# Self-attention block on one core: probabilities turned by VectorE block transposes and block transfers instead of TensorE transposes

### What is the reference?

```python
def _L0_conv_ref(x, Wq, bq, Wk, bk, Wv, bv, rel_h, rel_w):
    B, C, W, H = (32, 256, 32, 32)
    b, c, w, h = x.shape
    n = w * h
    xf = x.reshape(b, c, n)
    q = jnp.einsum('oc,bcn->bon', Wq, xf) + bq[None, :, None]
    k = jnp.einsum('oc,bcn->bon', Wk, xf) + bk[None, :, None]
    v = jnp.einsum('oc,bcn->bon', Wv, xf) + bv[None, :, None]
    content_content = jnp.einsum('bci,bcj->bij', q, k)
    rel = (rel_h + rel_w).reshape(c, n)
    content_position = jnp.einsum('cp,bcj->bpj', rel, q)
    attention = jax.nn.softmax(content_content + content_position, axis=-1)
    out = jnp.einsum('bcj,bij->bci', v, attention)
    return out.reshape(b, c, w, h)
...
x = x + _L0_conv_ref(_gn(x), ...)      # _gn: group norm over 16 groups, no scale
```

### What does the change do?

TensorE's transposes and their uses of the stage banks are gone. VectorE transposes a tile in 32x32 blocks within SBUF, and for every pair of tiles 16 DMAs on SyncE's queue carry the blocks to their partitions, in runs of 64 elements. ScalarE scales the probabilities in place of VectorE and makes the high part of two key tiles at a time (128x1024) from what has landed; GpSimd makes the low part, in order with its group norm work. Each value product is one step later, and the parts have two buffers. A score tile takes its rows in another order, so that a pair fills its runs; the u products and the bias are laid out for it. The load of the next image moves to ScalarE's queue and GpSimd's and VectorE's centring to step 2.

```diff
-MIDDLE = {0: [("u", 2)], 1: [("u", 3), ("v", 0), MEAN], 2: [("v", 1)], 3: [("v", 2), VAR],
-          4: [("v", 3)], 5: [("u", 0)], 6: [("u", 1)], 7: []}
+MIDDLE = {0: [("u", 2)], 1: [("u", 3), MEAN], 2: [("v", 0)], 3: [("v", 1), VAR],
+          4: [("v", 2)], 5: [("u", 0)], 6: [("u", 1)], 7: [("v", 3)]}
...
+    Q32 = 32
+    QUADS = P // Q32
+    MOVES = QUADS * QUADS * 16
+    PAIRS = T // 2
+    UNITS = T
...
+        blocks = sb("blocks", [P, 2, T, QUADS, 2 * Q32])
+        pt_raw = sb("pt_raw", [P, 2, T, HALF])
...
+            def move_pair(b, m):
+                h, slot = m // 2, m % 2
+                sp.wait_ge(turned, b * T + 2 * m + 2)
+                for i in range(QUADS):
+                    at = slice(i * P + slot * 2 * Q32, i * P + (slot + 1) * 2 * Q32)
+                    for j in range(QUADS):
+                        sp.dma_start(pt_raw[j * Q32:(j + 1) * Q32, h, :, at],
+                                     blocks[i * Q32:(i + 1) * Q32, slot, :, j, :]).then_inc(moved[m], 16)
...
+            def batch(b, first=False):
+                move_pair(b, 0)
                 if not first:
+                    store(b - 1, 0)
+                move_pair(b, 1)
+                if not first:
+                    load_resid(b, 0)
+                move_pair(b, 2)
+                if not first:
+                    store(b - 1, 1)
+                move_pair(b, 3)
+                if not first:
+                    load_resid(b, 1)
...
             def value_product(b, s, part_of):
-                quarter, h = (s + 3) % 4, 0 if s in (0, 5, 6, 7) else 1
+                n, quarter = b * UNITS + s - 6, (s - 6) % 4
+                slot = s % 2
...
+                pe.wait_ge(pt_lo_done, n + 1)
...
                 for s in range(STEPS):
                     score_tile(b, z, s, first)
-                    if not first or s > 0:
-                        turn_tile(b, s, part_of)
-                    if not first or s >= 5:
+                    if not first or s >= 6:
                         value_product(b, s, part_of)
...
+            def turned_high(b, s):
+                n, slot = b * UNITS + s - 5, (s - 5) % 2
+                h, quarter = (0 if s in (0, 5, 6, 7) else 1), (s - 5) % 4
+                if quarter == 0:
+                    landed = (b + 1 if s == 5 else b) * MOVES
+                    act.wait_ge(moved[2 * h], landed)
+                    act.wait_ge(moved[2 * h + 1], landed)
+                if not isinstance(n, int) or n >= 2:
+                    act.wait_ge(pv_done, n - 1)
+                act.activation(pt_hi[:, slot], pt_raw[:, h, 2 * quarter:2 * quarter + 2, :], ACT.Copy).then_inc(pt_hi_done, 1)
...
+            def normalise(b, s):
+                act.wait_ge(inv_done, b * T + s + 1)
+                act.activation(probs[:, s % 2, :], probs[:, s % 2, :], ACT.Copy,
+                               scale=row_inv[:, s % 2:s % 2 + 1]).then_inc(normed, 1)
...
                 for s in range(STEPS):
-                    if not first or s > 0:
-                        turned_high(b, s, part_of)
+                    if not first or s >= 5:
+                        turned_high(b, s)
+                    if s == 6 and load:
+                        load_x(b + 2)
                     exponent(b, s, first)
-                    if s == 2 and not last:
-                        square(b + 1)
+                    normalise(b, s)
                     for kind, c in SLOTS[part_of][s]:
...
+                    if s == 2 and not last:
+                        square(b + 1)
...
+            def turn(b, s, first):
+                m, slot = s // 2, (s // 2) % 2
+                if s % 2 == 0 and (not first or m >= 2):
+                    dve.wait_ge(moved[(m + 2) % PAIRS], (b + 1 if m >= 2 else b) * MOVES)
+                if s % TH == 1 and not first:
+                    dve.wait_ge(pt_lo_done, b * UNITS + s - 5)
+                dve.wait_ge(normed, b * T + s + 1)
+                at = slice((s % 2) * Q32, (s % 2 + 1) * Q32)
+                dve.transpose(blocks[:, slot].rearrange("p t j r -> p (t j) r")[:, :, at],
+                              probs[:, s % 2, :].rearrange("p (j r) -> p j r", r=Q32)).then_inc(turned, 1)
...
                     row_max(b, s)
-                    if not first or s > 0:
-                        turned_low(b, s, part_of)
-                    normalise(b, s)
-                    if not first and s in (0, 4):
+                    invert(b, s)
+                    if not first and s in (1, 5):
                         finish(b - 1, s // 4)
+                    if s == 2 and not last:
+                        centre(b + 1, 0, stage_use(b, MEAN, part_of))
+                    turn(b, s, first)
...
+            def turned_low(b, s):
+                n, slot = b * UNITS + s - 5, (s - 5) % 2
+                h, quarter = (0 if s in (0, 5, 6, 7) else 1), (s - 5) % 4
+                pool.wait_ge(pt_hi_done, n + 1)
+                pool.tensor_tensor(pt_lo[:, slot], pt_raw[:, h, 2 * quarter:2 * quarter + 2, :], pt_hi[:, slot].bitcast(F32),
+                                   ALU.subtract).then_inc(pt_lo_done, 1)
...
             def batch(b, z, part_of="middle"):
...
+                for s in range(STEPS):
+                    if not first or s >= 5:
+                        turned_low(b, s)
+                    if s < 2:
+                        u_low(b, s + 2)
+                    if s == 2 and not last:
+                        centre(b + 1, stage_use(b, MEAN, part_of))
+                    if s == 3 and not last:
+                        scale_z(b + 1, stage_use(b, VAR, part_of))
+                    if s == 4 and not last:
+                        z_low(b + 1, (z + 1) % 2)
+                    if s in (5, 6) and not last:
+                        u_low(b + 1, s - 5)
```

More of the change, by code:

```diff
@@ L43, with in_order @@
 NEXT = [MEAN, VAR, ("u", 0), ("u", 1)]
-MIDDLE = {0: [("u", 2)], 1: [("u", 3), ("v", 0), MEAN], 2: [("v", 1)], 3: [("v", 2), VAR],
-          4: [("v", 3)], 5: [("u", 0)], 6: [("u", 1)], 7: []}
+MIDDLE = {0: [("u", 2)], 1: [("u", 3), MEAN], 2: [("v", 0)], 3: [("v", 1), VAR],
+          4: [("v", 2)], 5: [("u", 0)], 6: [("u", 1)], 7: [("v", 3)]}
 AHEAD = [*NEXT, ("v", 0), ("v", 1)]
-SLOTS = {"first": {**MIDDLE, 1: [("u", 3), MEAN], 2: [("v", 2)], 3: [VAR]}, "middle": MIDDLE,
+SLOTS = {"first": {**MIDDLE, 2: [], 3: [VAR]}, "middle": MIDDLE,
          "last": {s: [use for use in uses if use not in NEXT] for s, uses in MIDDLE.items()}}
[L52 to L59, removed]
+def in_order(slots):
+    return [use for s in range(STEPS) for use in slots[s]]
+USES = {"ahead": AHEAD, **{part: in_order(slots) for part, slots in SLOTS.items()}}
 PER_BATCH = len(USES["middle"])
@@ L71, in stage_use @@
         return len(AHEAD) + n
-    if part == "tail":
-        n -= len(NEXT)
     return b * PER_BATCH + BEYOND + n
@@ L87, in attention_block @@
     assert KC == 2 and T == STEPS and HALF == Q and B % 2 == 0
-    assert PER_BATCH % 2 == 0 and all(len(uses) % 2 == 0 for uses in USES.values())
+    assert all(len(uses) % 2 == 0 for uses in USES.values())
     x_dram = x.rearrange("b (k p) w h -> b p k (w h)", p=P)
@@ L107, in attention_block @@
         v_lo = sb("v_lo", [P, T, C], F32R)
-        pt_hi = sb("pt_hi", [P, 2, T, HALF], F32R)
-        pt_lo = sb("pt_lo", [P, 2, T, HALF], F32R)
+        pt_hi = sb("pt_hi", [P, 2, 2, HALF], F32R)
+        pt_lo = sb("pt_lo", [P, 2, 2, HALF], F32R)
         at_hi = sb("at_hi", [P, KC, C], F32R)
@@ L176, in attention_block @@
         inv_done = sem("inv_done")
-        probs_ready = sem("probs_ready")
+        normed = sem("normed")
         turned = sem("turned")
+        moved = [sem(f"moved{m}") for m in range(PAIRS)]
         pt_hi_done = sem("pt_hi_done")
+        pt_lo_done = sem("pt_lo_done")
         pv_done = sem("pv_done")
@@ L193, in over_positions, with by_tile @@
             return stat.unsqueeze(1).unsqueeze(3).to_broadcast([P, W, GROUPS, H // GROUPS])
+        def by_tile(ap):
+            return ap.rearrange("p (i s r) -> p s i r", s=TH, r=Q32)
         def whole(ap):
@@ L212, in store, with load_resid @@
                 sp.dma_start(out_dram[b, :, :, h * HALF:(h + 1) * HALF], resid[:, h]).then_inc(stored[h], 16)
[L214 to L221, removed]
-                if not first:
-                    for h in range(2):
-                        store(b - 1, h)
-                        sp.dma_start(resid[:, h], x_dram[b, :, :, h * HALF:(h + 1) * HALF]).then_inc(resid_in[h], 16)
+            def load_resid(b, h):
+                sp.wait_ge(stored[h], b * 16)
+                sp.dma_start(resid[:, h], x_dram[b, :, :, h * HALF:(h + 1) * HALF]).then_inc(resid_in[h], 16)
+            def batch(b, first=False):
+                move_pair(b, 0)
+                if not first:
+                    store(b - 1, 0)
[8 more added lines that the diff above has]
+                    load_resid(b, 1)
             batch(0, first=True)
```

(129 more changed lines are left out.)

### What does the profiler show before the change?

One profiled execution on the slowest core, in us unless ns is written; L12 is line 12 of the kernel. 1 busy time (PEld: TensorE's weight loads), 2 busy tenths in 40 slices (PEclk: granted clock), 3 DMA queues, 4 the chain that ended last, 5 costly groups with the idle time before them and its releaser, 6 DMA issues.

```text
span 2038.8 us, 29480 instructions
## 1 busy us (share of the span) xinstructions
PE 2009.9 (99%) x10652; PEld 1715.9 (84%) x10652; DVE 1364.5 (67%) x1868; ACT 843.0 (41%) x1411; POOL 580.6 (28%) x291
## 2 busy tenths in 40 slices
PE   6999999999999999999999999999999999999998
PEld 5788888888888888888888888888888888888887
DVE  6667666667667676666676666766666766666654
ACT  3444443444344443434443444434444434444432
POOL 2233223233232332232331323322233313233210
PEclk8999999999999999999999999999999999999999
DMA  2111011111111110111111111101111011111011
GB/s 79 42 42 63 28 55 62 41 61 42 40 62 62 41 62 21 62 62 41 62 40 42 62 54 49 62 21 62 62 41 62 32 51 62 51 51 60 22 41 42
DMA packets 45488, 101.75 MB, mean 50 GB/s; under 512 B 3744, under 2 KB 4512, under 8 KB 45472
## 3 DMA queue, kind: packets, MB, share of 16 engines
q1 hardware_dynamic: 43536, 100.67, 14.6%
q10 hardware_dynamic: 1936, 0.85, 0.2%
HBM read 67.96 MB, written 33.55 MB: 50 GB/s over the span
## 4 chain that ended last, share of the span: by engine, by line
PE 97%; DVE 1%; ACT 0%; DMA 0%; ACTq 0%; POOL 0%; issue 0%; DVEq 0%
PE scores L320 34%; PE sums L352 11%; PE sums L351 11%; PE sums L353 11%; PE stage L332 11%; PE stage L305 3%; PE stage L304 3%; PE stage L303 3%; PE stage L291 3%; PE stage L293 3%; PE stage L292 3%; PE stage L277 0%; DMA rel_sb<-in_L_conv_rel_w 0%; PE sums L363 0%; PE scores L246 0%; PE sums L365 0%
## 5 line engine op out<-in xcount | busy, mean ns | idle before, releaser
L462 ACT ACTIVATE pt_hi<-stage 128x512 fp32r<-128x512 f32 x512 | 278.4, 596 | 587.7 <-PE stage L332 587.7
L592 DVE TENSOR_REDUCE neg_max<-scores 128x1 f32<-128x1024 f32 x256 | 312.8, 1222 | 278.4 <-PE scores L320 278.4
L703 POOL TENSOR_TENSOR u_lo<-u_sum,u_hi 128x512 fp32r<-128x512 f32 x126 | 163.3, 1296 | 940.9 <-ACT u_hi L444 940.9
L351 PE MATMUL sums<-pt_hi,v_hi 128*128 128x512 f32 x1008 | 413.9, 411 | 0.0
L352 PE MATMUL sums<-pt_lo,v_hi 128*128 128x512 f32 x1008 | 393.6, 390 | 0.0
L353 PE MATMUL sums<-pt_hi,v_lo 128*128 128x512 f32 x1008 | 393.1, 390 | 0.0
L586 DVE TENSOR_TENSOR pt_lo<-stage,pt_hi 128x512 fp32r<-128x512 f32 x512 | 327.1, 680 | 0.1
L320 PE MATMUL scores<-z_hi,u_hi 128*128 128x512 f32 x1024 | 322.7, 396 | 0.0
L320 PE MATMUL scores<-z_lo,u_hi 128*128 128x512 f32 x1024 | 317.9, 392 | 0.0
L320 PE MATMUL scores<-z_hi,u_lo 128*128 128x512 f32 x1024 | 317.2, 391 | 0.0
L470 ACT ACTIVATE probs<-scores,neg_max 128x1024 f32<-128x1024 f32 x256 | 286.9, 1121 | 21.7 <-DVE neg_max L592 21.7
(11 more groups left out here) (64 smaller groups left out, 2394.4 us busy)
## 6 DMA issues: line engine op xcount, KB each, us to landing
front<-in_x SPq DMA_DIRECT2D x32, 1024.0 KB, 6.7
resid<-in_x SPq DMA_DIRECT2D x64, 512.0 KB, 3.8
out<-resid SPq DMA_DIRECT2D x63, 512.0 KB, 2.8
out<-resid SPq DMA_DIRECT2D x2, 256.0 KB, 2.1
wq_sb<-in_L_conv_Wq ACTq DMA_DIRECT2D x1, 256.0 KB, 6.1
wk_sb<-in_L_conv_Wk ACTq DMA_DIRECT2D x1, 256.0 KB, 7.8
wv_sb<-in_L_conv_Wv ACTq DMA_DIRECT2D x1, 256.0 KB, 9.6
bq_sb<-in_L_conv_bq ACTq DMA_DIRECT2D x2, 0.5 KB, 8.9
```

The lines of the kernel that those rows point to most:

```text
L351: pe.matmul(sums[:, c, :], v_hi[:, j, w], pt_hi[:, h, j, :], start=(j == 0), stop=False)
L462: act.activation(pt_hi[:, t // TH, 4 * q:4 * q + 4, at], bank_of(("turn", s, q), part_of)[:].rearrange("p (j i) -> p j i", j=4), ACT.Copy) ...
L592: dve.tensor_reduce(neg_max[:, s % 2:s % 2 + 1], scores[s % 2][:], AX.X, ALU.max, negate=True).then_inc(max_done, 1)
L703: pool.tensor_tensor(u_lo[:, m, at], u_sum[:, c % 2, :], u_hi[:, m, at].bitcast(F32), ALU.subtract).then_inc(u_ready, 1)
```

### How long did it take before?

| what | before |
|---|---|
| median time, 3 runs | 2042.51 us (2041.02 to 2044.08) |
| span of the profiled execution | 2038.8 us |
| busy TensorE / VectorE / ScalarE / GpSimd | 99% / 67% / 41% / 28% |
| DMA, mean | 50 GB/s |
| one batch (three periods of L688: 932.6 to 1119.9 us) | 62.4 us |
| granted TensorE clock, mean | 0.997 |
| L592 row maximum, VectorE, 128x1024 | 1222 ns |
| L470 exponent, ScalarE, 128x1024, and its sum's reading | 1121 and 206 ns |
| L599 scaling, VectorE, 128x1024 | 833 ns |
| L586 low part of turned probabilities, VectorE, 128x512 | 680 ns |
| L435 copy of 128x1024 in SBUF, ScalarE | 1052 ns |
| L703 subtraction of 128x512 in SBUF, GpSimd | 1296 ns |
| L607 adding the residual, VectorE, 2 per half | 742 ns |

### Did it help?

The edit cost 7.8% of the run time.

The changed kernel takes 2200.43 us (median of 4 runs, 2198.25 to 2200.68) against 2041.76 us before: a ratio of 1.0778, 95% interval 1.0763 to 1.0793. It is 159 us slower.

What follows compares the result with a forecast made beforehand. TensorE, 99% busy, bounds the kernel before; after, the way around the transposes decides: 31 batches of +0.7 us and 10 us at the end give 2074 us. Predicted 2070 us, range 1940 to 2200.

Steps and rivals of the forecast that it cites:

- What TensorE saves: TensorE's transposes, 7.0 us of a 62.4 us batch, go with no other work added, so TensorE alone allows 55.4 us.
- Where the saving goes: The saving turns into TensorE's wait before the product of step 5, at +0.7 us a batch.
- the length of that loop: From a batch's last scores through moves, ScalarE, GpSimd, VectorE and back to TensorE: about 64 us, against a 62.4 us batch.
- overlaps: Allowance on the summed hops of a batch: about 64 us becomes 62 to 65 us.
- TensorE's part: TensorE's product, u, and the scores and products of steps 6 and 7 at the end of the sum: 13 us.
- The landing: A pair's 16 DMAs, 4096 packets at some 34 ns over 16 engines: 10 us from transpose to landing.
- The low part on the loop: GpSimd's low part, 2.5 us, in order behind centring and behind power and scaling.
- The tail: After the last scores of the kernel, moves and low parts add 10 us at the end.
- One had the moves land in 7 us: Moves land in 7 us and hops overlap: loop 59 us, kernel about 1945 us; faster was given 0.36.
- The other, packets of 60 ns: Packets of the moves take 60 ns, a pair needs 17 us, kernel 2200 us or more; slower was given 0.59.

### Why was the prediction wrong?

The prediction was 2070 us, between 1940 and 2200, slower at 0.59. The direction was the likelier one forecast; the time came out just above the range.

**What TensorE saves: right.** The prediction took 7.0 us a batch off TensorE for the transposes, leaving 55.4; a stretch of four steps without a wait took 27.7 us, which is 55.4 for eight.

**Where the saving goes: right in kind.** The prediction drew one loop through the batches (moves, ScalarE's high part, GpSimd's low part and centring, squares, variance, scaling, another low part, the product of step 5) and had TensorE wait there. It does, 5.2 us a batch. The main cause of the slower kernel is this loop, in which each batch makes TensorE wait 7.7 us, and slows its clock for another 3.8, against 7.0 saved: 4.5 us more in each batch, and 15.1 us more after the last scores. Two parts of the change carry it. With the low parts moved from GpSimd to VectorE the kernel took 2071.1 us, with 4 DMAs instead of 16 for a pair (without the shift between partitions, so not a usable kernel) 2119.7, and with both 1937.5, against 2200.4 changed and 2041 before. The low parts on GpSimd are the larger part, 129 us alone; neither alone accounts for the loss, because removing one leaves TensorE waiting on what is left of the loop.

**The failed step: the length of that loop.** "About 64 us, with overlaps 62 to 65" became +0.7 us a batch in the sum, a batch of 63.1 us; it measures 66.9, +4.5. The terms as they are written add up to 64.9. One round of the changed kernel, from the product of step 5 at 1009.27 us to the same product 67.2 us later, can be read piece by piece:

| piece of the loop, us | predicted | measured |
|---|---|---|
| softmax and transpose of the last scores | 5.5 | 5.1 |
| moves, transpose to landing | 10 | 12.1 |
| high part and softmax of step 1, adding the residual, u | 8.5 | 6.1 |
| high part, low part, centring | 7 | 6.9 |
| squares and their sum | 4.4 | 4.3 |
| softmax, transpose and variance of step 3 | 6.5 | 5.8 |
| power, scaling, low part | 10 | 10.5 |
| TensorE: product of step 5 to the last scores | 13 | 16.3 |
| sum | 64.9 | 67.1 |

Each piece begins when the one before it has ended, so the 1.8 us taken off for overlaps did not come. That is one half of the 3.8 us that were missing; the rest (2.2 us in this round, which is 0.3 longer than the mean) is terms that were too small, less what others had too much:

- TensorE's part measures 16.3 us instead of 13. The slow clock, which the prediction left out, is 2.4 of it: the product of step 5 takes 5.1 us after the wait instead of 2.7. The other 0.9 was missing at full clock already.
- The landing was taken as 10 us, from 34 ns a packet. The packets take less and the issues more. The moves' queue was busy 39.0% of 16 engines, 13,700 us; about 3,200 of these are residual loads and stores at the rate before, which leaves, as an estimate, some 20 ns for a run of 256 B and 5 us for a pair. But each of the 16 issues holds SyncE 0.61 us, where a load of the image took 0.37 before, so a pair has landed 12.1 us after its transpose (1030.7 to 1042.8).
- The low part on the loop takes 3.3 us instead of 2.5, as VectorE's low part of z is under way when it starts; with power and scaling it makes 0.5 us more than the 10 in the sum.

How far each alone lengthens the batch was run apart for the landing only: with 4 DMAs the batch fell by 2.1 us, to 64.8, where the exponent of step 1 waits for its row maximum instead.

**The wait before the variance statistic was not seen.** The prediction placed squares and their sum on the loop and did not ask whether TensorE's statistic of step 3 would stand still for them; it waits 2.2 us a batch.

**The tail** was 10 us in the sum and is 15.1: TensorE waits 9.5 us there for the last pair, and its product then starts at a slow matmul of 0.77 us.

**The rivals.** One had the moves land in 7 us, a loop of 59 us and a kernel of 1945 us. With 4 DMAs a pair lands, as an estimate from 3.3 us of issues and 4.1 to landing, in about 7 us, but the batch takes 64.8 us and the kernel 2119.7; only together with the low parts off GpSimd does it reach 1937.5. The other, packets of 60 ns and a landing of 17 us, named 2200 us or more. The measured 2200.4 matches it by chance: the landing is 12.1 us, and a packet takes some 20 ns.

### What carries over to other kernels?

Work taken from a saturated engine is a gain only up to the next loop: add that loop's hops in order of the queues, because an operation that waits for a transfer holds back all that its engine's queue has behind it, and take nothing off the sum for overlaps that no row shows. When TensorE begins to wait some us in each round, price the clock too: here 7.7 us of waits cost another 3.8. And a transfer cut into 16 DMAs is priced by its issues, 0.61 us each here, before its bytes.

### What did the runs show of the hardware?

- An issue of 256 runs of 256 B within SBUF holds SyncE 0.61 us (median of 2048), an issue of 256 longer runs for the next image 0.37 us (median of 31, before). Issues of 1024 runs of 256 B take 0.71 us (median of 512), with single ones up to 4.7. So the count of DMAs, not of runs, sets most of the issue time here.
- A VectorE instruction with two inputs in SBUF and a GpSimd one get in each other's way, and the rows look as if the one that starts second waits for the end of the first. Before, VectorE's centring of 128x1024 started at 979.14 us, 0.05 us ahead of GpSimd's, and took 1.22 us; GpSimd's took 3.19. In the changed kernel VectorE's centring starts at 1051.18, while a low part of GpSimd runs until 1052.74, and ends at 1053.81: 2.63 us, and 1.07 after the low part. GpSimd's own centring, 1052.70 to 1055.83, ends 2.02 us after VectorE's, just as it did before (980.36 to 982.38). With the low parts made on VectorE, its centring starts 1.1 us after GpSimd's (1055.87 against 1054.75), takes 3.10 us, and ends 1.09 us after GpSimd's. The same goes for GpSimd's low part of step 4: 3.3 us beside VectorE's low part of z, 2.4 elsewhere. The Trainium skill, page "GPSIMD Engine Reference", section "Key points", says that GpSimd shares its SBUF interfaces with VectorE and contends with VectorE instructions that have two SBUF inputs; these rows agree, and the row maximum, whose one input is in PSUM, stayed at 1215 to 1222 ns.
- The granted clock fell from 1.00 to 0.50 within a gap of TensorE of 4.4 us and stayed there for some 5 us of full work. After the gap of 2.2 us (1058.1 to 1060.3) it fell as well: the first microsecond of work ran at full pace, then the matmuls until about 1065 us ran at the slow one, with a mean grant of 0.60 over 1063.1 to 1065.9.
